# Feed-forward on four-bit levels: one operation for both tiles of a batch, Silu on ScalarE, the weights quantized in two passes

## The chip, the cores and the metric

One Trainium2 chip, one core. The time is device microseconds (us) of one execution. The kernel before takes 4241.09 us, the median of three runs that lie between 4234.27 and 4243.06 us.

## The reference

The kernel computes a block of four layers on an input of 16 batches of 256 tokens with 128 features. Each layer is an attention and a feed-forward, each behind a layer norm with a shift and a scale per batch, and each added to x through a gate per batch. The change touches one of the eight parts, the feed-forward of layer 1:

```python
h = _layernorm(x) * (1 + cb) + sb            # x: [16, 256, 128]
gate = fp4_linear(h, w_gate)                 # w_gate, w_up: [352, 128]
y = fp4_linear(h, w_up)
x = x + gb * fp4_linear(silu(gate) * y, w_down)   # w_down: [128, 352]

def fp4_linear(x, w): return einsum('bsk,nk->bsn', fp4_quant_dequant(x), fp4_quant_dequant(w))

def fp4_quant_dequant(x):                    # blocks of 16 along the last dimension
    scale = max(max(abs(xb)) / 6, 1e-12)     # one per block
    idx = searchsorted([0.25, 0.75, 1.25, 1.75, 2.5, 3.5, 5.0], abs(xb / scale))
    return [0, 0.5, 1, 1.5, 2, 3, 4, 6][idx] * sign(xb) * scale
```

So every operand of the three products, weights and activations alike, goes through the same quantization by blocks of 16.

## The kernel before

x lies in SBUF for the whole run. The parts are stages that run one after the other, each a block of programs for the five engines, with a barrier behind it. The weights of the next stage are loaded by SyncE during the present one. The stage of the change is built by `LevelsFfn`; `layer1_ffn` puts it together.

A batch is 256 tokens, that is two tiles of 128 tokens (QT = 2). The stage first quantizes its weights, in `begin_vector` with `begin_scalar` and `begin_tensor`, and then runs a software pipeline of depth 3 over the 16 batches (`all_turns`): 18 turns, of which turns 2 to 15 are full. In a full turn the newest batch (k = 0) is normed and its h quantized and turned, the batch before it (k = 1) goes through the inner layer, and the one before that (k = 2) through the product with w_down and the addition to x. The first three turns and the last ones are written out, the rest is a loop with two turns in its body.

The order of the work in a turn is a list written by hand, `ORDERS["f1"]`. Every engine walks the same list and does its own share of each step, in that order; what an engine does not take part in costs it nothing. Semaphores carry the data dependences. A `Ring` is a set of PSUM banks with a semaphore for full and one for free. A `Chain` makes VectorE wait for the completion of its own last instruction where the next one reads what that wrote (`chain.link`).

The quantization is the class `Quant` and does not change. On one tensor of so many columns it is, on VectorE: `vector_top`, a reduction over blocks of 16 and three small operations (scale, reciprocal, a factor), one value per block; `vector_unit`, the division, as a product of full width; on ScalarE `scalar`, an Abs and a Relu of full width; and on VectorE again `vector_levels`, three operations of full width, which wait for ScalarE's two. The wide operations take as many columns as the tensor has: 256 for h of a batch, 352 for one tile of the inner layer, 384 for a padded weight matrix.

In the inner layer of one batch (k = 1) each tile goes by itself: TensorE multiplies for the gate and for the up projection (L2186), each into a bank of its own; ScalarE computes tanh(gate / 2) out of PSUM (L2227); VectorE computes (tanh + 1) * gate (L2289) and the product with up (L2293), which is twice the silu product, and the missing factor 0.5 comes in at the end, in `finish` (L2306). Then `top`, `unit`, `levels` of that tile by VectorE and ScalarE, and TensorE turns the quantized tile by three transposes (L2193), whose result ScalarE copies out in two operations (L2234, L2235). TensorE's share of a turn is, by the list: gate and up of tile 0, gate and up of tile 1, the twelve matmuls of `out` (L2201), the two transposes of h (`(0, "turned")`, L2178), the three and three of the inner layer.

The weights are three passes on one set of buffers: gate, up, down. A pass is top, unit, levels on VectorE, three transposes by TensorE, and a copy of the result by VectorE (L2256 for gate and up, L2258 and L2259 for down); each pass starts when the one before has been copied.

Of the kernel before, what the change touches and what calls it, by code (L numbers as in the profile page):

```python
# [13 lines left out]
P = 128  # L14
# [466 lines left out]
class Attention:  # L481
# [44 lines left out]
    def finish_x(self, dve, chain, tail, turn, qt, bank):  # L526
# [848 lines left out]
def weights_of_levels(w, dram, res):  # L1375
    w.raw = [w.put(by_tile(dram["L1_ffn_w_gate"]), 3, D), w.put(by_tile(dram["L1_ffn_w_up"]), 3, D), w.put(dram["L1_ffn_w_down"], 352)]
    w.rows = w.put(row_of(res["mod_dram"]), BATCH, 2, D)
    w.pairs[-1] = (w.rows.rearrange("p b n d -> p (b n d)"), row_of(res["mod_dram"]))
# [733 lines left out]
class LevelsFfn:  # L2112
# [4 lines left out]
    def __init__(self, s, nc, res, w):  # L2117
# [4 lines left out]
        self.quantized = s.sb("quantized", [P, 3 * D])  # L2122
# [4 lines left out]
        self.tanh, self.gated = s.sb("tanh", [P, QT, I]), s.sb("gated", [P, QT, I])  # L2127
# [7 lines left out]
        self.ahead, self.started, self.tanh_ready = s.sem("ahead"), s.sem("started"), s.sem("tanh_ready")  # L2135
        self.hq_ready, self.hiddenq_ready = s.sem("hq_ready"), s.sem("hiddenq_ready")
        self.chained = [s.sem(f"chained{k}") for k in range(3)]
        self.links = {0: Norm.ROW_LINKS + Quant.LINKS, 1: QT * Quant.LINKS, 2: 1}
        self.b0 = {"vbank": [self.hq_turned.banks[0], self.outs.banks[0]]}
        for name in ("vbank_full", "vbank_read", "chained", "quantized_ready"):  # L2140
            self.b0[name] = s.sem("w_" + name)
        self.weights = [(self.raw[0][:, :, :].rearrange("p t d -> p (t d)"), 3 * D),
                        (self.raw[1][:, :, :].rearrange("p t d -> p (t d)"), 3 * D), (self.raw[2][:, :], I)]
# [4 lines left out]
    def shares(self, turn):  # L2148
        return (Share(self.gates, turn, {1: QT}), Share(self.ups, turn, {1: QT}), Share(self.turned, turn, {1: QT}),
                Share(self.hq_turned, turn, {0: 1}), Share(self.outs, turn, {2: 1}))  # L2150
# [6 lines left out]
    def begin_tensor(self, pe):  # L2157
        turns = Turns(self.b0)
        for n in range(3):
            pe.wait_ge(self.b0["quantized_ready"], n + 1)  # L2160
            bank = turns.fill(pe)
            for t, (r0, rows) in enumerate(self.parts):
                if n < 2:
                    mm = pe.transpose(bank[:, r0:r0 + rows], self.quantized[0:rows, t * D:(t + 1) * D],
                                      self.res["ident"][0:rows, 0:rows])
                else:
                    mm = pe.transpose(bank[0:rows, t * P:(t + 1) * P], self.quantized[:, r0:r0 + rows], self.res["ident"][:, :])
            turns.full(mm)

    def tensor(self, pe, turn):  # L2170
        gates, ups, turned, hq_turned, outs = self.shares(turn)
        for k, kind, *at in in_turn(self.order(), turn):
# [7 lines left out]
            elif kind == "in":  # L2180
                t, = at
# [24 lines left out]

    def begin_scalar(self, act):
        act.wait_ge(self.started, 1)
        for n in range(3):
            self.of_weights.scalar(act, self.nc, self.below[:, 0:1], self.weights[n][1], n + 1)  # L2210
        for ring in (self.hq_turned, self.turned):
            ring.start(act)

    def scalar(self, act, turn):
        _, _, turned, hq_turned, _ = self.shares(turn)
        I = self.I
        for k, kind, *at in in_turn(self.order(), turn):
# [6 lines left out]
            elif kind == "in":  # L2224
                t, = at
                act.wait_ge(self.gates.full, b * QT + t + 1)
                self.nc.scalar.activation(self.tanh[:, t, :], self.gates.banks[t][:, 0:I], ACT.Tanh,  # L2227
                                          scale=0.5).then_inc(self.tanh_ready, 1)
            elif (k, kind) == (1, "unit"):
                self.of_hidden[at[0]].scalar(act, self.nc, self.below[:, 0:1], I, b + 1)  # L2230
# [8 lines left out]
    def begin_vector(self, dve):  # L2239
        I, b0 = self.I, self.b0  # L2240
# [4 lines left out]
        turns = Turns(b0)  # L2245
        chain = Chain(dve, b0["chained"], 0, 0)
        for n in range(3):
            src, cols = self.weights[n]
            if n:
                turns.settled(dve)  # L2250
            self.of_weights.vector_top(dve, chain, src, cols)
            self.of_weights.vector_unit(dve, src, cols)
            self.of_weights.vector_levels(dve, chain, self.quantized[:, 0:cols], cols, n + 1).then_inc(b0["quantized_ready"], 1)
            bank = turns.take(dve)
            if n < 2:
                ins = dve.tensor_copy(self.w_in[:, n, :], bank[:, 0:I])  # L2256
            else:
                dve.tensor_copy(self.w_down[:, 0:2, :].rearrange("p t d -> p (t d)"), bank[:, 0:2 * P])  # L2258
                ins = dve.tensor_copy(self.w_down[0:I - 2 * P, 2, :], bank[0:I - 2 * P, 2 * P:3 * P])  # L2259
            turns.read(ins)  # L2260
        turns.settled(dve)
        for ring in (self.gates, self.ups, self.outs):
            ring.start(dve)

    def vector(self, dve, turn):
        gates, ups, _, _, outs = self.shares(turn)
        chains = {k: Chain(dve, self.chained[k], turn.batch(k), self.links[k]) for k in turn.live}
        I, res = self.I, self.res
        for k, kind, *at in in_turn(self.order(), turn):
# [15 lines left out]
            elif kind == "hidden":  # L2285
                t, = at
                bank = gates.take(dve)
                dve.wait_ge(self.tanh_ready, b * QT + t + 1)
                gates.emptied(dve.scalar_tensor_tensor(out=self.gated[:, t, :], in0=self.tanh[:, t, :], scalar=1.0,  # L2289
                                                       in1=bank[:, 0:I], op0=ALU.add, op1=ALU.mult))  # L2290
                gates.settled(dve)
                bank = ups.take(dve)
                ups.emptied(dve.tensor_tensor(self.hidden[:, t, :], bank[:, 0:I], self.gated[:, t, :], ALU.mult))  # L2293
                ups.settled(dve)
            elif kind == "top":
                self.of_hidden[at[0]].vector_top(dve, chain, self.hidden[:, at[0], :], I)
            elif kind == "unit":
                self.of_hidden[at[0]].vector_unit(dve, self.hidden[:, at[0], :], I)
            elif kind == "levels":
                t, = at  # L2300
                self.of_hidden[t].vector_levels(dve, chain, self.hiddenq[:, t, :], I, b + 1).then_inc(self.hiddenq_ready, 1)
# [1400 lines left out]
```

## Time and profile before

| | us |
|---|---|
| median of three runs | 4241.09 |
| the profiled execution | 4243.5 |
| its span, first to last instruction | 4241.6 |
| the stage of the change, first reduction to last addition to x | 282.1 |
| of it the weights | 19.4 |
| of it turns 3 to 15, thirteen turns | 207.5 |

The profile is one execution. Outside the span lie 1.9 us. The stage runs from 2195.47 to 2477.60 us of the span. Over the whole span TensorE is busy for 82%, VectorE for 73%, ScalarE for 51% of the time, but these are means over eleven stages with different limits, and what the change is worth is read from its own stage. A row of the timeline gives start, duration, engine, line, operation and names; `x2` after a row means two instructions merged into it. In brackets stands the idle time of the engine ahead of it, with what ended it.

### The profile page before, as it was taken

The page shows a single profiled execution, that of the slowest core. Times are in us where ns is not written, and L with a number is a line of the kernel's source. Part 1 is how long each engine was busy: PE and PEld are TensorE (multiplying, and loading weights), DVE is VectorE, ACT ScalarE, POOL GpSimd, SP SyncE. Part 2 cuts the span into 40 slices and gives each one's busy share as a digit, 9 for nine tenths or more (in the row PEclk, how much of TensorE's full clock was granted, in tenths as well). Part 3 has the DMA queues.
Part 4 walks back from the last instruction along what each step waited for, and adds up shares of the span by engine and source line. Part 5 has one row for each costly group of instructions (what it writes and reads, how often), then busy time and mean ns, then how long its engine had stood idle before and what let it go on. Part 6 is the DMA issues. An engine that isn't in the chain of part 4 may idle for free. (4 is left out here: it accounts for less than half of the span.)

```text
span 4241.6 us, 98937 instructions
## 1 busy us (share of the span) xinstructions
PE 3464.4 (82%) x35845; PEld 2417.8 (57%) x35845; DVE 3104.5 (73%) x7365; ACT 2156.4 (51%) x4430; POOL 382.2 (9%) x340
## 2 busy tenths in 40 slices
PE   5899999899899989999964456899779987677776
PEld 3555555555688856767653344566556656444444
DVE  5777777776699946666658877888568876777766
ACT  2666666666577634444433333677337761344431
POOL 1000000000000000000000001333013310100000
PEclk6999999999999979999987778999989999788888
DMA  3000000000100000000000000000000000000000
GB/s 102 3 4 4 4 4 4 5 4 4 37 0 0 0 36 2 2 2 2 2 15 0 0 23 0 16 0 0 14 6 1 0 3 0 17 3 3 3 2 20
DMA packets 30854, 36.77 MB, mean 9 GB/s; under 512 B 14456, under 2 KB 24720, under 8 KB 29200
## 3 DMA queue, kind: packets, MB, share of 16 engines
q1 hardware_dynamic: 30480, 31.55, 2.4%
q8 instruction: 264, 4.33, 0.4%
q14 instruction: 110, 0.90, 0.1%
HBM read 27.39 MB, written 2.18 MB: 7 GB/s over the span
## 5 line engine op out<-in xcount | busy, mean ns | idle before, releaser
L1021 DVE TENSOR_REDUCE a_row_max<-a_to_dve_bank 128x4 f32<-128x1024 f32 (+1 forms) x512 | 625.3, 1221 | 155.0 <-PE a_to_dve_bank L810 140.0
L912 ACT ACTIVATE res_arena<-a_to_act_bank 128x1024 f32<-128x1024 f32 x384 | 385.5, 1024 | 271.3 <-PE a_to_act_bank L810 130.7
L828 PE MATMUL a_to_dve_bank<-a_kT,a_qT 64*128 64x256 bf16 (+1 forms) x2560 | 216.1, 267 | 61.2 <-DVE a_row_max L1021 55.2
L3162 ACT ACTIVATE w_probs<-w_scores_bank,w_shift,w_inverse 128x128 f32<-128x128 f32 x512 | 191.8, 484 | 131.9 <-DVE w_shift L3273 131.9
L1660 ACT ACTIVATE a_probs<-a_scores_bank,a_shift 128x256 f32<-128x256 f32 (+1 forms) x512 | 211.3, 452 | 90.3 <-DVE a_shift L1717 88.8
L866 PE MATMUL a_outs<-res_arena,a_v 128*32 128x128 f32 x6144 | 252.4, 291 | 1.2 <-ACT a_featured L921 0.9
L1670 ACT COPY a_probsT<-a_turned_bank 128x512 f32<-128x512 f32 x192 | 116.6, 607 | 246.0 <-PE a_turned_bank L1584 245.9
L3190 POOL TENSOR_TENSOR w_inverse<-w_total,w_power 128x16 f32<-128x16 f32 x64 | 184.5, 2901 | 442.7 <-DVE w_total L3236 442.7
L847 PE MATMUL a_to_act_bank<-a_qT,a_kT 64*128 64x128 bf16 (+1 forms) x1792 | 206.9, 309 | 17.3 <-issue 12.1
L866 PEld LDWEIGHTS a_outs<-res_arena,a_v 128*32 128x32 f32 x6144 | 156.3, 114 | 83.9 <-issue 60.1
L903 ACT COPY a_qT<-a_to_act_bank 128x2048 bf16<-128x2048 bf16 (+1 forms) x96 | 151.7, 1581 | 64.3 <-PE a_to_act_bank L758 64.1
L828 PEld LDWEIGHTS a_to_dve_bank<-a_kT,a_qT 64*128 64x128 bf16 x2560 | 83.5, 97 | 163.7 <-DVE a_row_max L1021 106.3
L912 ACT ACTIVATE a_probs<-a_to_act_bank 128x1024 f32<-128x1024 f32 x128 | 131.2, 1025 | 78.2 <-PE a_to_act_bank L847 38.3
L1699 DVE TENSOR_TENSOR a_qk<-a_proj_bank,res_arena 128x512 f32<-128x512 f32 x128 | 88.4, 690 | 97.6 <-PE a_proj_bank L1560 97.4
L246 POOL TENSOR_TENSOR a_rstd<-a_var,a_power 128x2 f32<-128x2 f32 x64 | 44.8, 700 | 1265.3 <-DVE a_var L220 1265.2
L810 PE MATMUL a_to_dve_bank<-res_paired 64*128 64x256 bf16 (+2 forms) x1536 | 154.1, 280 | 0.0
L1560 PE MATMUL a_proj_bank<-a_hT,res_arena 128*128 128x256 f32 x512 | 145.8, 410 | 6.7 <-DVE a_qk L1699 5.5
L2779 ACT ACTIVATE f_up_raw<-f_ups_bank,f_b_up 128x256 f32<-128x256 f32 x256 | 109.4, 492 | 79.3 <-PE f_ups_bank L2733 79.3
L921 ACT COPY a_featured<-a_outs 128x512 f32<-128x512 f32 x160 | 94.0, 588 | 107.9 <-PE a_outs L866 107.9
L1715 DVE TENSOR_REDUCE a_row_max<-a_scores_bank 128x4 f32<-128x1024 f32 (+1 forms) x96 | 117.2, 1221 | 38.6 <-PE a_scores_bank L1627 37.8
L2742 PE MATMUL f_downs_bank<-res_arena,f_hidden 128*128 128x128 f32 x1024 | 137.0, 279 | 10.1 <-DVE f_hidden L2878 10.1
L3029 PE MATMUL w_proj_bank<-res_arena,w_hT 128*128 128x512 f32 x256 | 137.6, 648 | 8.7 <-DVE w_hT L2939 8.7
(388 smaller groups left out, 8706.6 us busy)
## 6 DMA issues: line engine op xcount, KB each, us to landing
res_gate<-gates SPq DMA_DIRECT2D x8, 1024.0 KB, 7.4
a_qT<-a_maxT SPq DMA_DIRECT2D x192, 8.0 KB
a_qT<-a_maxT SPq DMA_DIRECT2D x192, 2.0 KB
res_arena<-in_L_gate_up SPq DMA_DIRECT2D x1, 2048.0 KB
res_arena<-mod_rows SPq DMA_DIRECT2D x1, 2048.0 KB, 7.2
out<-res_x SPq DMA_DIRECT2D x1, 2048.0 KB, 8.7
cst_wmod<-in_L_wmod SPq DMA_DIRECT2D x4, 384.0 KB, 4.4
res_arena<-in_L_w SPq DMA_DIRECT2D x1, 1536.0 KB, 6.4
```

The source lines that it names most:

```text
L810: mm = pe.matmul(out, self.res["half_ident"][r, n, :], self.res["half_masks"][r, 2 * which + n:2 * which + n + 1, cols].broadcast_to([64, ...
L828: mm = pe.matmul(bank[:, c:c + w], self.qT[slot][r, row + u, qt * P:(qt + 1) * P], self.kT[slot][r, (row + u) // a.sets, 0:w], start=(u == ...
L847: mm = pe.matmul(out, self.kT[slot][r, head, keys], self.qT[slot][r, 4 * c + u:4 * c + u + units, queries], start=(u == 0), stop=True, ski ...
L866: mm = pe.matmul(self.outs[32 * u:32 * u + 32, col:col + P], self.v[slot][:, kb, 2 * head + half, :], self.probs[n % 4][:, half, u * P:(u ...
L903: to_act.emptied(self.nc.scalar.copy(self.qT[turn.slot(k, 3)][:, self.pack_rows * m:self.pack_rows * (m + 1), t * P:(t + 1) * P], bank[:, ...
L912: to_act.emptied(self.nc.scalar.activation(self.probs[exps % 4][:, :, :].rearrange("p a q -> p (a q)"), bank[:, :], ACT.Exp, scale=self.a. ...
L1021: to_dve.emptied(dve.tensor_reduce(self.row_max[:, qt, :, row:row + units], bank[:, :].rearrange("p (a u k) -> p a u k", a=2, u=units), AX ...
L1560: mm = pe.matmul(bank[:, i * TOK:(i + 1) * TOK], self.w[:, n * P:(n + 1) * P], self.hT[:, :], start=(i == 0), stop=True, skip_group_check= ...
L1660: ins = self.nc.scalar.activation(self.probs[n % 2][:, c, i * w:(i + 1) * w], bank[:, c * 512 + i * w:c * 512 + (i + 1) * w], ACT.Exp, bia ...
L3029: proj.filled(pe.matmul(bank[:, :], self.hT[slot][:, self.SPANS[t]], self.w[:, c * self.INNER:(c + 1) * self.INNER], start=True, stop=True))
L3162: ins = self.nc.scalar.activation(self.probs[t][:, c, g, :], scored[:, at_bank:at_bank + P], ACT.Exp, bias=self.shift[:, t, c, g:g + 1], s ...
L3190: pool.tensor_tensor(self.inverse[slot][:, t, :, :].rearrange("p c h -> p (c h)"), self.total[slot][:, t, :, :].rearrange("p c h -> p (c h ...
```

## The change

It has four parts. Both tiles of the inner layer (k = 1) are handled in single operations of 704 columns: one set of `Quant` buffers with 704 columns in place of two with 352, and the rings `gates` and `ups` have one double bank each in place of two single ones (TensorE still issues one matmul per tile and weight, into its half). The tanh, the operation that follows it on VectorE and the factor 0.5 are replaced by one Silu of ScalarE that reads both halves of the gates' double bank. The list is reordered. The weights are quantized in two passes, gate and up as one tensor of 768 columns with buffers of their own, and down with its own; ScalarE copies gate and up out of PSUM.

```diff
     "f1": [
-        (0, "stats"), (0, "centre"), (1, "in", 0), (1, "hidden", 0), (1, "in", 1), (1, "top", 0), (0, "h"),
-        (1, "hidden", 1), (1, "unit", 0), (1, "top", 1), (0, "top"), (1, "unit", 1), (0, "unit"), (1, "levels", 0),
-        (2, "out"), (0, "levels"), (0, "turned"), (1, "levels", 1), (2, "finish"), (1, "turned", 0),
+        (0, "stats"), (0, "centre"), (1, "in"), (0, "h"), (0, "top"), (1, "hidden"), (0, "unit"), (2, "out"),
+        (1, "top"), (1, "unit"), (2, "finish"), (0, "levels"), (0, "turned"), (1, "levels"), (1, "turned", 0),
         (1, "turned", 1)],
...
-        self.of_h, self.of_hidden = Quant(s, "qh", TOK), [Quant(s, f"qi{t}", I) for t in range(QT)]
-        self.of_weights = Quant(s, "qw", 3 * D)
-        self.gates, self.ups, self.turned = Ring(s, "gates", 2), Ring(s, "ups", 2), Ring(s, "turned", 2)
+        self.of_h, self.of_hidden = Quant(s, "qh", TOK), Quant(s, "qi", QT * I)
+        self.of_weights = [Quant(s, "qw", 6 * D), Quant(s, "qd", I)]
+        self.gates, self.ups, self.turned = Ring(s, "gates", 1, width=2), Ring(s, "ups", 1, width=2), Ring(s, "turned", 2)
...
@@ tensor: a step "in", and what the transposes wait for
                 for n, ring in enumerate((gates, ups)):
                     bank = ring.fill(pe)
-                    ring.filled(pe.matmul(bank[:, 0:self.I], self.hqT[turn.slot(k, 2)][:, t * P:(t + 1) * P], self.w_in[:, n, :],
-                                          start=True, stop=True))
+                    for t in range(QT):
+                        mm = pe.matmul(bank[:, t * 512:t * 512 + self.I], self.hqT[turn.slot(k, 2)][:, t * P:(t + 1) * P],
+                                       self.w_in[:, n, :], start=True, stop=True)
+                    ring.filled(mm)
             elif (k, kind) == (1, "turned"):
                 t, = at
-                pe.wait_ge(self.hiddenq_ready, b * QT + t + 1)
+                pe.wait_ge(self.hiddenq_ready, b + 1)
...
@@ begin_scalar, begin_vector: the weights
+        for quant, (_, cols) in zip(self.of_weights, self.weights):
+            quant.scalar(act, self.nc, self.below[:, 0:1], cols, 1)
+        for n, ring in enumerate((self.hq_turned, self.turned)):
+            act.wait_ge(self.w_turned, n + 1)
+            self.nc.scalar.copy(self.w_in[:, n, :], ring.banks[0][:, 0:self.I]).then_inc(self.w_ready, 1)
...
+        for quant, (src, cols) in zip(self.of_weights, self.weights):
+            quant.vector_top(dve, chain, src, cols)
+            quant.vector_unit(dve, src, cols)
+        for quant, quantized, (_, cols) in zip(self.of_weights, ..., self.weights):
+            quant.vector_levels(dve, chain, quantized, cols, 1).then_inc(self.quantized_ready, 1)
...
@@ scalar: a step "in"
-                act.wait_ge(self.gates.full, b * QT + t + 1)
-                self.nc.scalar.activation(self.tanh[:, t, :], self.gates.banks[t][:, 0:I], ACT.Tanh,
-                                          scale=0.5).then_inc(self.tanh_ready, 1)
+                bank = gates.take(act)
+
+                act.wait_ge(self.ups.free, b + 1)
+                gates.emptied(self.nc.scalar.activation(self.gated[:, :, :], self.both(bank), ACT.Silu))
...
@@ vector: a step "hidden", and "finish"
-                gates.emptied(dve.scalar_tensor_tensor(out=self.gated[:, t, :], in0=self.tanh[:, t, :], scalar=1.0,
-                                                       in1=bank[:, 0:I], op0=ALU.add, op1=ALU.mult))
-                gates.settled(dve)
                 bank = ups.take(dve)
-                ups.emptied(dve.tensor_tensor(self.hidden[:, t, :], bank[:, 0:I], self.gated[:, t, :], ALU.mult))
+                dve.wait_ge(self.gates.free, b + 1 + 1)
+                ups.emptied(dve.tensor_tensor(self.hidden[:, :, :], self.both(bank), self.gated[:, :, :], ALU.mult))
                 ups.settled(dve)
...
-                for t in range(QT):
-                    ins = dve.scalar_tensor_tensor(out=self.scratch[:, t, :], in0=bank[:, t * P:(t + 1) * P], scalar=0.5,
-                                                   in1=g, op0=ALU.mult, op1=ALU.mult)
-                outs.emptied(ins)
+                outs.emptied(dve.tensor_tensor(self.scratch[:, :, :], bank[:, 0:TOK].rearrange("p (t d) -> p t d", t=QT),
+                                               g.unsqueeze(1).broadcast_to([P, QT, D]), ALU.mult))
```

The steps `top`, `unit` and `levels` of k = 1 call the same methods of `Quant` as before, once with 704 columns. The three raw weight matrices are loaded in another order into the same space, by as many transfers.

## Rows read from the trace of the kernel before

**Rows 1.** Windows of the stage: stretch, its length, busy time by engine, granted clock.
```profile
2195.47:2214.91 19.44, 2.60 (x9) 1.48 (x9) 11.82 (x31) 3.36 (x6) 0.00 (x0) 0.50 0.23 75
2214.91:2252.77 37.86, 12.96 (x43) 8.40 (x43) 30.80 (x95) 11.06 (x26) 2.19 (x3) 0.64 0.00 0
2252.77:2460.27 207.50, 95.50 (x364) 67.11 (x364) 181.59 (x535) 69.52 (x170) 10.34 (x13) 0.71 0.00 0
2460.27:2477.60 17.33, 10.92 (x41) 7.95 (x41) 10.92 (x30) 5.09 (x14) 0.00 (x0) 0.70 0.00 1
```

**Rows 2.** Timeline around the start of one full turn, three engines.
```profile
2332.63 0.52 DVE L2107 TENSOR_TENSOR f_hiddenq<-f_qi_level,f_qi_scale 128x352 f32<-128x352 f32 x1
...
2333.21 0.90 PE L2193 MATMUL f_turned_bank<-res_ident,f_hiddenq 128*128 128x128 f32 x3 [0.23 <-DVE f_hiddenq L2107]
...
2333.90 1.38 PE L2186 MATMUL f_gates_bank<-f_w_in,f_hqT 128*128 128x352 f32 x2
...
2334.29 0.49 DVE L213 BATCH_NORM_STATS2 f_stats<-res_x 128x6 f32 x2
...
2335.40 0.80 POOL L246 TENSOR_TENSOR f_rstd<-f_var,f_power 128x2 f32<-128x2 f32 x1 [15.14 <-DVE f_var L220]
...
2338.56 0.61 DVE L238 SCALAR_TENSOR_TENSOR f_h<-f_centred,f_rstd,res_arena 128x128 f32<-128x128 f32 x2 [0.24 <-DVE f_qi_inverse L2086]
...
2342.16 0.42 DVE L2083 TENSOR_REDUCE f_qh_top<-f_h 128x16 f32<-128x256 f32 x1
...
2343.32 0.52 DVE L2090 TENSOR_TENSOR f_qi_unit<-f_hidden,f_qi_inverse 128x352 f32<-128x352 f32 x1
```

**Rows 3.** Timeline of TensorE in three turns and in the stage's end.
```profile
2379.37 0.69 PE L2178 MATMUL f_hq_turned_bank<-res_ident,f_hq 128*128 128x128 f32 x2 [7.84 <-DVE f_hq L2107]
...
2382.82 0.88 PE L2186 MATMUL f_ups_bank<-f_w_in,f_hqT 128*128 128x352 f32 x2
...
2384.73 1.50 PE L2201 MATMUL f_outs_bank<-f_w_down,f_hiddenT 128*128 128x128 f32 x12
...
2427.78 0.69 PE L2178 MATMUL f_hq_turned_bank<-res_ident,f_hq 128*128 128x128 f32 x2 [8.49 <-DVE f_hq L2107]
...
2432.38 1.38 PE L2186 MATMUL f_gates_bank<-f_w_in,f_hqT 128*128 128x352 f32 x2
2433.55 1.12 PE L2186 MATMUL f_ups_bank<-f_w_in,f_hqT 128*128 128x352 f32 x2
...
2470.53 0.55 PE L2193 MATMUL f_turned_bank<-res_ident,f_hiddenq 128*128 128x128 f32 x3 [3.67 <-DVE f_hiddenq L2107]
2472.09 0.90 PE L2193 MATMUL f_turned_bank<-res_ident,f_hiddenq 128*128 128x128 f32 x3 [1.01 <-DVE f_hiddenq L2107]
2473.61 2.93 PE L2201 MATMUL f_outs_bank<-f_w_down,f_hiddenT 128*128 128x128 f32 x12 [0.62 <-ACT f_hiddenT L2235]
```

**Rows 4.** Groups by form, VectorE and ScalarE.
```profile
L2289 DVE SCALAR_TENSOR_TENSOR f_gated<-f_tanh,f_gates_bank 128x352 f32<-128x352 f32 x32 | 16.7, 520 | 9.2 <-ACT f_tanh L2227 5.1 <-DVE f_h L238 1.3 <-DVE f_centred L231 1.3
L2083 DVE TENSOR_REDUCE f_qi_top<-f_hidden 128x22 f32<-128x352 f32 x32 | 16.5, 515 | 0.5
L1021 DVE TENSOR_REDUCE a_row_max<-a_to_dve_bank 128x4 f32<-128x1024 f32 x384 | 468.9, 1221 | 109.4 <-PE a_to_dve_bank L810 94.8 <-PE a_to_dve_bank L828 11.3
L2097 ACT ACTIVATE f_qi_over<-f_qi_size,f_below 128x352 f32<-128x352 bf16 x32 | 18.8, 588 | 1.0
```

**Rows 5.** Timeline of VectorE in the first pass over the weights.
```profile
2198.67 0.56 DVE L2104 SCALAR_TENSOR_TENSOR f_qw_level<-f_qw_over,f_qw_unit 128x384 f32<-128x384 f32 x1 [1.30 <-ACT f_qw_over L2097]
...
2201.36 0.53 DVE L2256 COPY f_w_in<-f_hq_turned_bank 128x352 f32<-128x352 f32 x1 [0.94 <-PE f_hq_turned_bank L2164]
```

**Rows 6.** Groups of ScalarE: the table load of stage 2, a group of one.
```profile
L2763 ACT ACT_TABLE_LOAD x1 | 1.3, 1283 | 14.9 <-DVE f_lowered L2834 14.9
```

**Rows 7.** Timeline of ScalarE around the table load of the third stage.
```profile
1530.34 1.28 ACT L1660 ACT_TABLE_LOAD   x1 [52.03 <-DVE a_shift L1717]
1531.64 0.37 ACT L1660 ACTIVATE a_probs<-a_scores_bank,a_shift 128x128 f32<-128x128 f32 x1
```

More of the change, by code:

```diff
@@ L1375, in weights_of_levels @@
 def weights_of_levels(w, dram, res):
-    w.raw = [w.put(by_tile(dram["L1_ffn_w_gate"]), 3, D), w.put(by_tile(dram["L1_ffn_w_up"]), 3, D), w.put(dram["L1_ffn_w_down"], 352)]
+    w.raw = [w.room(2, 3, D), w.put(dram["L1_ffn_w_down"], 352)]
+    w.pairs += [(w.raw[0][:, n, :, :], by_tile(dram[f"L1_ffn_w_{x}"])) for n, x in enumerate(("gate", "up"))]
     w.rows = w.put(row_of(res["mod_dram"]), BATCH, 2, D)
@@ L2148, in shares @@
     def shares(self, turn):
-        return (Share(self.gates, turn, {1: QT}), Share(self.ups, turn, {1: QT}), Share(self.turned, turn, {1: QT}),
+        return (Share(self.gates, turn, {1: 1}), Share(self.ups, turn, {1: 1}), Share(self.turned, turn, {1: QT}),
                 Share(self.hq_turned, turn, {0: 1}), Share(self.outs, turn, {2: 1}))
@@ L2157, in begin_tensor @@
     def begin_tensor(self, pe):
[L2158 to L2161, printed above, removed]
+        pe.wait_ge(self.quantized_ready, 1)
+        for n, bank in enumerate((self.hq_turned.banks[0], self.turned.banks[0])):
             for t, (r0, rows) in enumerate(self.parts):
[L2163 to L2168, printed above, removed]
+                mm = pe.transpose(bank[:, r0:r0 + rows], self.quantized[0][0:rows, n, t * D:(t + 1) * D],
+                                  self.res["ident"][0:rows, 0:rows])
+            mm.then_inc(self.w_turned, 1)
+        pe.wait_ge(self.quantized_ready, 2)
+        for t, (r0, rows) in enumerate(self.parts):
+            mm = pe.transpose(self.outs.banks[0][0:rows, t * P:(t + 1) * P], self.quantized[1][:, r0:r0 + rows], self.res["ident"][:, :])
+        mm.then_inc(self.w_turned, 1)
+        pe.wait_ge(self.w_ready, 2)
+        pe.wait_ge(self.down_ready, 1)
     def tensor(self, pe, turn):
@@ L2203, in tensor, with flat, both @@
                 outs.filled(mm)
+    def flat(self, tile):
+        return tile[:, :, :].rearrange("p t n -> p (t n)")
+    def both(self, bank):
+        return bank[:, :].rearrange("p (t n) -> p t n", t=QT)[:, :, 0:self.I]
     def begin_scalar(self, act):
         act.wait_ge(self.started, 1)
-        for n in range(3):
-            self.of_weights.scalar(act, self.nc, self.below[:, 0:1], self.weights[n][1], n + 1)
-        for ring in (self.hq_turned, self.turned):
+        for quant, (_, cols) in zip(self.of_weights, self.weights):
[3 more added lines that the diff above has]
+            self.nc.scalar.copy(self.w_in[:, n, :], ring.banks[0][:, 0:self.I]).then_inc(self.w_ready, 1)
+        act.wait_ge(self.w_ready, 2)
+        for ring in (self.hq_turned, self.turned, self.gates):
             ring.start(act)
     def scalar(self, act, turn):
-        _, _, turned, hq_turned, _ = self.shares(turn)
+        gates, _, turned, hq_turned, _ = self.shares(turn)
         I = self.I
@@ L2244, in begin_vector @@
         self.norm.start(dve)
[L2245 to L2262, printed above, removed]
+        chain = Chain(dve, self.w_chained, 0, 0)
+        for quant, (src, cols) in zip(self.of_weights, self.weights):
+            quant.vector_top(dve, chain, src, cols)
+            quant.vector_unit(dve, src, cols)
+        for quant, quantized, (_, cols) in zip(self.of_weights, (self.quantized[0][:, :, :].rearrange("p n d -> p (n d)"),
+                                                                 self.quantized[1][:, :]), self.weights):
+            quant.vector_levels(dve, chain, quantized, cols, 1).then_inc(self.quantized_ready, 1)
+        bank = self.outs.banks[0]
+        dve.wait_ge(self.w_turned, 3)
+        dve.tensor_copy(self.w_down[:, 0:2, :].rearrange("p t d -> p (t d)"), bank[:, 0:2 * P])
+        dve.tensor_copy(self.w_down[0:I - 2 * P, 2, :], bank[0:I - 2 * P, 2 * P:3 * P]).then_inc(self.down_ready, 1)
+        dve.wait_ge(self.down_ready, 1)
+        for ring in (self.ups, self.outs):
             ring.start(dve)
     def vector(self, dve, turn):
-        gates, ups, _, _, outs = self.shares(turn)
+        _, ups, _, _, outs = self.shares(turn)
         chains = {k: Chain(dve, self.chained[k], turn.batch(k), self.links[k]) for k in turn.live}
```

32 lines of the change are left out of this document (12 added, 20 removed).

## The prediction

> **What bounds the kernel now.** The kernel is a string of stages with a barrier behind each, so I read its own stage and nothing of the means over the span. The windows of the stage come first [rows 1]: 19.44 us of weights, then the pipeline. In turns 3 to 15, thirteen turns in 207.50 us (15.96 each), VectorE is busy for 181.59 us, TensorE for 95.50, ScalarE for 69.52. The reader is to see that VectorE's 2.0 us of idle per turn are spread over small gaps behind its own results, so it is the bound, and that TensorE's mean granted clock is 0.71, so it works partly at the lower level (1.2 GHz) and has time to spare. Second comes the timeline around the start of a turn [rows 2], for the distance between the last `levels` of one turn and the first product of the next: this is cover that TensorE and ScalarE have now and that the new list takes away. Third TensorE's own timeline [rows 3], for its pace at both clocks, since the question is who is late once VectorE has less to do.
>
> **VectorE's work in a full turn.** An operation at 352 columns takes 0.515 to 0.525 us and one at 1024 columns 1.22 us [rows 4], on a double PSUM bank at that, so 1.05 ns a column and 0.15 us for each operation: at 704 columns 0.89. A link of the chain adds 0.035. The bounds for 704 are 0.84 (704/1024 of the wide row) and 1.05 (two narrow ones); I take 0.89, as the two rows lie on one line. Per turn:
> - The two `gated` operations go: 2 x (0.520 + 0.035) = 1.11.
> - `hidden`: 2 x 0.56 become 0.93, so 0.19. `top`: the reduction saves 0.18, the three small operations run once and not twice, 0.55. `unit` 0.08. `levels`: six operations become three and the wait for ScalarE's Relu of h (about 0.2, since h is now handed over earlier) goes, 0.65. Together 1.65.
> - `finish`: two operations become one, 0.1.
> That is 2.9, so 15.96 becomes 13.1 if nobody is late.
>
> **What is late next.** Call T0 the end of the last `levels` of a turn (2333.15 in [rows 2]). VectorE then does the statistics, waits for GpSimd's rstd, which ends 1.91 behind the start of the statistics (2334.29 to 2336.20), then h, 0.61 + 0.04, and top of h, 1.16 (2342.16 to 2343.32) [rows 2]. Before, `finish` stood between T0 and the statistics and products came tile by tile; now the statistics follow T0 at once, and VectorE reaches `hidden` at T0 + 3.7, in the turn behind the loop's edge some 0.5 later: T0 + 3.9.
> TensorE now has all six transposes of the inner layer behind T0, where it had three. Three take 0.69 (2333.21 to 2333.90 [rows 2]), so the first product starts at T0 + 0.06 + 1.38 = 1.44. The order is gate, gate, up, up. At the lower clock two products start 1.17 apart (2432.38 to 2433.55) and one is there 1.38 + 0.04 after its start [rows 3]: the last up is there at 1.44 + 3 x 1.17 + 1.42 = T0 + 6.4. The clock rises on the way. Counted from a turn's first transpose, with TensorE at work nearly without a break, it rose in 3.6 to 4.0 us in the quickest turn (2379.37, with the product at 2382.82 already partly fast) and in some 6.3 in the slowest (2427.78, the product at 2433.55 partly slow); over the 15 turns the mean is about 5.0. From T0 + 0.06 that is a rise at T0 + 5.05, and what is left of the 6.4 goes at twice the pace: T0 + 5.7, with 5.0 and 6.4 as bounds. Silu needs the gates alone, there at T0 + 4.05; at 704 columns it takes between 0.59 and 1.18 (one and two of ScalarE's rows at 352 [rows 4]) and is done by 5.3. So a new wait of VectorE for `f_ups_bank`, about 1.8 us in every turn, eats most of the 2.9.
> Behind it the turn goes on for 13.1 - 3.9 = 9.2 us by VectorE's work, or 8.95 when I add up `hidden` 0.93, unit of h 0.33, `top` 1.87, `unit` 0.80, `finish` 1.0, levels of h 1.27, `levels` 2.75; I take 9.05. Nothing else is late in it: ScalarE's Abs and Relu at 704 (0.87 each, between 0.59 and 1.18) end 1.8 behind `unit`, and `finish` with levels of h cover 2.2 (at 1.18 each VectorE would wait 0.2); `out`, twelve matmuls of 1.50 or at the lower clock 2.93 [rows 3], starts some 5.7 behind T0 and is wanted at 9.7.
> The turn: 5.7 + 9.05 = 14.75, so 1.2 less. Thirteen turns: -15.7. TensorE's two-bank rings cost nothing: the bank of turn n is read 9 us ahead of the fill of turn n + 1.
>
> **The turns at the ends.** Turn 0 has no inner layer. Turn 1: the products come one behind the other as now, Silu and its table load (below) are there 0.5 after the last up; then VectorE has only h's levels to cover ScalarE's 1.8. I work out T0 at 2235.95 where it is 2237.46: -1.5. Turn 2 takes 15.3 now (the rest of the 37.86 [rows 1]): -0.6. The last two turns take 17.33 [rows 1]. There one tile of the inner layer has covered the waits of the other; in one pass it is 5.7 + 0.93 + 1.87 + 0.89, ScalarE's 1.8 bare, 2.75 of levels: 14.0, then six transposes and the copies, 2.3, the twelve matmuls at the lower clock, 2.93, and `finish`, 1.0: 20.2, so +2.9. This is the one place where the wide operations lose.
>
> **The weights**, 19.44 now with VectorE busy for 11.82 [rows 1]. The remaining 7.6 are three waits for ScalarE (1.30 in [rows 5]) and three for the transposes (0.94), and links. Afterwards: five wide operations at 768 columns (0.95, the same line) for ten of 0.556, -0.8; three small ones fewer, -0.5; two copies of 0.53 on ScalarE beside `levels` of down, -1.1; ScalarE's pair at 768 takes 1.9, and top and unit of down, 1.75, stand beside it, the pair of down beside the wide levels: of three waits 0.2 stays, -3.5; one of three waits for TensorE stays, at the end, -1.9; links, -0.3. Sum -8.1. If the first pair were not covered, it would be -6.4.
>
> **The table of ScalarE.** Tanh, Abs and Relu have no table load in this stage, Silu may need one. Where a stage has a function outside the loaded set, there is a single load of 1.283 us, also in the stage of the experts, which mixes Sigmoid with Relu and Identity in a loop [rows 6]; and the next activation starts 1.30 after the load's start [rows 7]. So I count one load in turn 1 (it is in the -1.5) and one in the next stage at its first Exp, on that stage's path at its start: +1.0, between 0 (if Silu's set holds Exp) and 1.3. The Trainium skill (ScalarE: Activation LUTs, What ACT_TABLE_LOAD costs) states about 2.66 us for every switch, the load and a drain of 1.38. The rows show no such drain between the load and its activation; by the page's figure the two loads would make the sum 2 to 3 us worse. The same page (Table sets: the hidden batching unit) says that relu, copy and abs are in every set, by which no turn needs a second load.
>
> **Sum.** -8.1 - 1.5 - 0.6 - 15.7 + 2.9 + 1.0 = -22.0. The profiled execution took 4243.5, which is 2.4 above the median; the same step from the median gives 4219.
>
> **Rivals.**
> - The clock stays up: TensorE's pause is shorter now (from T0 + 7.2 to the transposes of h at T0 + 12, before 8 us). Then the last up is there at about T0 + 3.4, VectorE never waits, and a turn is 13.1: 2.9 x 13 in place of 15.7, and some 2.5 at the ends, so 4195. Against it: at the end of the stage, 3.67 behind the last matmul three transposes still take 0.55, and 1.01 of idle later 0.90 [rows 3]. The new pauses are 4.8 and 2, so like these. 0.06.
> - Half the gain: ScalarE's and VectorE's wide operations at their upper bounds (6 x 0.16 and 0.2 a turn), or the clock rising late in each turn (T0 + 6.4, 0.7 a turn). Then 13 turns gain 0 to 7: 4227 to 4234. For it: the spread of the rise is wide. Against it: the straight line of the rows. 0.17.
> - The change does not do what it says: Silu's set lacks Abs or Relu, and the table is switched twice a turn, between gates' wait and Silu and ahead of the Abs of h. By the rows (1.30 each) Silu is ready at T0 + 4.05 + 1.30 + 0.8 = 6.15, so +0.4 a turn, and the second load fits under `hidden` and unit of h: -16, 4225. This goes to the other side once a switch holds ScalarE for more than 2.4 us: Silu then ends beyond T0 + 7.3, which costs 1.6 x 14 = 22, and every further 0.1 costs 1.4. At 2.7 us a switch the time is 4245. For it: nothing shows that the set has all three. Against it: one load per stage in a loop of mixed functions [rows 6], no gap behind a load [rows 7]. 0.06, a third of it beyond the point. The Trainium skill's 2.66 for a switch is what would carry it there.
>
> **How the numbers follow.** My forecast, 4210 to 4226, has 0.68; the clock 0.06; half the gain 0.17; the switches 0.06; 0.03 for what I don't see, either side. A measurement of this kernel can tell about 0.2%, 8.5 us, so same is 4232.6 to 4249.6: it takes 0.05 of the half gain, 0.02 of the switches and 0.01 of the rest; slower takes 0.02 of these two. Faster 0.90, same 0.08, slower 0.02; as an unseen wait in a hand-made list costs more often than it pays, I say 0.88, 0.08, 0.04. The range leaves the clock's case and the far end of the half gain out: 4203 to 4231.
>
> **What would show it.** The stage from 282.1 to about 259. In the waits: `f_hidden` for `f_ups_bank`, 1 to 2.5 us in each turn; turns of 14.0 to 15.4; the 704-column operations at 0.89; the weights at 11.3; two table loads more; the stage's last two turns longer by 3. I am wrong if VectorE waits for `f_gated` in place of the ups (Silu is late), for Relu ahead of `levels`, or not at all.

## The result, and the profile after

The changed kernel takes 4209.03 us, the median of four runs (4205.92 to 4209.45), beside 4242.08 (4234.27 to 4243.39) of the kernel before on the same chip: a ratio of 0.992, with a 95% interval of 0.9908 to 0.9931, 33 us faster. The prediction was 22 us faster, at 4219. Time of this kernel is read in stages, from the first small memset of a stage to that of the next. The profiled executions differ by 34.3 us of span (4241.6 and 4207.3). Of this, 26.9 lie in the stage of the change (286.15 to 259.27 by the memsets, 282.13 to 255.24 by the windows), 6.7 in a stage whose code the change does not touch, and 0.7 in all the others together.

The windows of the stage in the changed kernel; the columns and the stretches are those of [rows 1]: the weights, turns 0 to 2, thirteen turns, the last two.

```profile
2195.21:2206.39 11.18, 2.34 (x9) 1.57 (x9) 9.32 (x22) 3.65 (x6) 0.00 (x0) 0.52 0.40 130
2206.39:2242.64 36.25, 14.17 (x40) 8.52 (x40) 26.94 (x75) 11.10 (x20) 2.18 (x3) 0.64 0.00 0
2242.64:2431.30 188.66, 94.08 (x364) 67.00 (x364) 149.71 (x378) 62.29 (x130) 10.30 (x13) 0.74 0.00 0
2431.30:2450.45 19.15, 10.58 (x44) 8.35 (x44) 7.75 (x13) 4.56 (x11) 0.00 (x0) 0.68 0.00 1
```

VectorE has 31.9 us less to do in the thirteen turns (181.59 to 149.71), but they are only 18.8 shorter. It now stands idle for 39.0 us where it stood idle for 25.9. Its waits in these turns (engine, tile and line, who ended the wait; total us, times, longest):

```profile
DVE f_hidden L2292 <- PE f_ups_bank L2184: 22.1, 13, 2.7
DVE f_h L238 <- POOL f_rstd L246: 5.7, 13, 0.4
DVE res_x L2307 <- DVE f_scratch L2303: 1.9, 12, 0.2
DVE f_qh_level L2104 <- DVE res_x L2307: 1.7, 6, 0.5
```

So the wait for the ups (the results of the up projection, `f_ups_bank`) is there in every turn, 1.70 us in the mean. The timeline around the start of two turns shows where it comes from; it answers to [rows 2]:

```profile
2328.51 0.89 DVE L2107 TENSOR_TENSOR f_hiddenq<-f_qi_level,f_qi_scale 128x704 f32<-128x704 f32 x1
2329.32 0.48 DVE L213 BATCH_NORM_STATS2 f_stats<-res_x 128x6 f32 x2
2329.53 1.54 PE L2192 MATMUL f_turned_bank<-res_ident,f_hiddenq 128*128 128x128 f32 x6 [2.04 <-DVE f_hiddenq L2107]
2330.86 2.56 PE L2184 MATMUL f_gates_bank<-f_w_in,f_hqT 128*128 128x352 f32 x4
2333.21 2.49 PE L2184 MATMUL f_ups_bank<-f_w_in,f_hqT 128*128 128x352 f32 x4
2333.45 0.76 ACT L2237 ACTIVATE f_gated<-f_gates_bank 128x704 f32<-128x704 f32 x1 [1.81 <-PE f_gates_bank L2184]
2335.80 0.89 DVE L2292 TENSOR_TENSOR f_hidden<-f_ups_bank,f_gated 128x704 f32<-128x704 f32 x1 [2.65 <-PE f_ups_bank L2184]
...
2344.03 0.89 DVE L2107 TENSOR_TENSOR f_hiddenq<-f_qi_level,f_qi_scale 128x704 f32<-128x704 f32 x1
2345.06 1.54 PE L2192 MATMUL f_turned_bank<-res_ident,f_hiddenq 128*128 128x128 f32 x6 [2.04 <-DVE f_hiddenq L2107]
2348.74 1.56 PE L2184 MATMUL f_ups_bank<-f_w_in,f_hqT 128*128 128x352 f32 x4
2350.39 0.89 DVE L2292 TENSOR_TENSOR f_hidden<-f_ups_bank,f_gated 128x704 f32<-128x704 f32 x1 [1.73 <-PE f_ups_bank L2184]
```

The last `levels` ends at 2329.40, and TensorE has six transposes and then four products in front of it (the trace counts two matmuls for a product, hence x4 for the gates of both tiles). The first turn runs them nearly all at the lower clock, the ups in 2.49; in the second the clock rises ahead of the ups, which take 1.56. The wait follows, 2.65 and 1.73. Silu is not in the way: it ends 1.6 us ahead of `hidden` in the first turn.

The wide operations, as groups (count, busy us, mean ns of one):

```profile
L2107 DVE TENSOR_TENSOR f_hiddenq<-f_qi_level,f_qi_scale 128x704 f32<-128x704 f32 x16 | 14.3, 892 | 0.5
L2083 DVE TENSOR_REDUCE f_qi_top<-f_hidden 128x44 f32<-128x704 f32 x16 | 14.1, 879 | 0.0
L2097 ACT ACTIVATE f_qi_over<-f_qi_size,f_below 128x704 f32<-128x704 bf16 x16 | 14.1, 882 | 0.5
L2237 ACT ACTIVATE f_gated<-f_gates_bank 128x704 f32<-128x704 f32 x16 | 12.1, 757 | 26.2 <-PE f_gates_bank L2184 26.2
```

### The profile page after: what moved, and what is told of

Read it like the earlier page. It is cut to its first block and busy times, and to the rows that moved or that the text cites. A ratio compares the mean times of both kernels' runs of the same rounds, so it can differ in the third digit from the quotient of the medians.

```text
span 4207.3 us, 98481 instructions
## 1 busy us (share of the span) xinstructions
PE 3462.6 (82%) x35845; PEld 2418.0 (57%) x35845; DVE 3057.0 (73%) x7163; ACT 2147.7 (51%) x4384; POOL 381.0 (9%) x340
## 5 line engine op out<-in xcount | busy, mean ns | idle before, releaser
L890 ACT CAST a_packed_q<-a_misc_bank 128x1536 bf16<-128x1536 f32 (+1 forms) x64 | 61.3, 958 | 164.8 <-PE a_misc_bank L735 164.6
```

## The experiments

All are compared with the kernel before on the same chip. Where a stage is given without a window it is the time from its first memset to the next stage's. Of the four parts of the change, the weights and Silu were run apart; the operations of 704 columns and the new list were not, so what each of these two is worth is open.

**The weights alone.** The kernel before with only the two-pass quantization of the weights, the rest as it was.

```diff
-        self.quantized = s.sb("quantized", [P, 3 * D])
+        self.quantized = [s.sb("quantized", [P, 2, 3 * D]), s.sb("quantized_down", [P, self.I])]
...
+        for n, ring in enumerate((self.hq_turned, self.turned)):
+            act.wait_ge(self.w_turned, n + 1)
+            self.nc.scalar.copy(self.w_in[:, n, :], ring.banks[0][:, 0:self.I]).then_inc(self.w_ready, 1)
```

> The kernel before with one part of the change alone: the weights quantized in two passes. My theory puts 8.3 us on this part (19.44 us before the first statistics, 11.18 in the changed kernel), and nothing of it is given back by the turns, whose work is the same: the stage 274 us where it was 282.1, the time 8 below before. A rival, that the turns give it back or that part of the gain came from a shorter wait elsewhere, expects 3 or less. The small-head attention of layer 3, whose code no edit touches, took 463.1 us in the profile of before and 456.4 in that of the changed kernel: if this is the spread of that stage from one execution to the next, its length here is any value between; if it belongs to the new inner layer, it is 463 here.

Measured 4233.16, ratio 0.9976 (0.9967 to 0.9984), 10.4 us faster. The first statistics of the pipeline come 11.7 us behind the stage's start where they came 19.9 behind it: the weights alone are 8.2 shorter, and their term of -8.1 holds. The stage went from 286.15 to 279.04, 7.1 less, so the turns, whose code is the same, gave 1.1 back: the unchanged turns are longer by some 0.1 every second time. Of the rest of the gain 2.5 lie in the stage of the small heads (below).

**Silu taken back.** The changed kernel with tanh on ScalarE and the gated operation, 704 columns wide, on VectorE; the 0.5 is put into w_down.

```diff
-                gates.emptied(self.nc.scalar.activation(self.gated[:, :, :], self.both(bank), ACT.Silu))
+                act.wait_ge(self.gates.full, b + 1)
+                self.nc.scalar.activation(self.tanh[:, :, :], self.both(self.gates.banks[0]), ACT.Tanh,
+                                          scale=0.5).then_inc(self.tanh_ready, 1)
...
+                gates.emptied(dve.scalar_tensor_tensor(out=self.gated[:, :, :], in0=self.tanh[:, :, :], scalar=1.0,
+                                                       in1=self.both(bank), op0=ALU.add, op1=ALU.mult))
```

> The changed kernel, but with tanh(gate / 2) on ScalarE and (tanh + 1) * gate on VectorE, at 704 columns, in place of Silu; the factor 0.5 goes into w_down once. This brings back an operation of 0.89 us on VectorE in every turn. My theory: VectorE has waited for the up projection in each turn (32.1 us over 16), and the operation goes into this wait; it costs 0 in the turns where the clock rises late and 0.5 where it rises early, some +5 over the stage, and -1 in the next stage, since both table loads are gone: 2 to 6 us above the changed kernel. The rival, that VectorE is still what bounds the turn, expects 16 x 0.93 = +15 us.

Measured 4209.85, ratio 0.9925 (0.9913 to 0.9937), against 0.992 (0.9908 to 0.9931) with Silu: no difference that these runs tell. 14.9 us of work came back to VectorE (16 x 0.93), and the stage grew by 5.1 (259.27 to 264.36). VectorE's waits in the stage, of this kernel and then of the changed one:

```profile
DVE f_gated L2292 <- ACT f_tanh L2235: 21.5, 16, 4.8
DVE f_hidden L2296 <- PE f_ups_bank L2184: 1.9, 5, 0.6
```

```profile
DVE f_hidden L2292 <- PE f_ups_bank L2184: 32.1, 16, 4.9
```

The ups' 32.1 us of the whole stage have become 21.5 for the tanh, with 1.9 left for the ups behind them: the waits took in 8.7 of the 14.9. The stage's +5.1 is what was expected of it (+5, and not the rival's +15); the 2 to 6 expected of the whole kernel did not show in the medians. The next stage was to gain 1 with both table loads gone and gained nothing (169.1 against 168.5). As the list stands, the part of the change that looks largest, one function for two operations, is worth 5 us by the trace and nothing that the medians show.

**TensorE kept busy.** The changed kernel with ten matmuls of 352 columns more in each turn, on data that is there, into banks that are filled anew afterwards: seven ahead of the transposes of h, three ahead of those of the inner layer.

```diff
+                if 1 in turn.live:
+                    self.fill_up(pe, bank, self.BEFORE_H)     # 7
                 pe.wait_ge(self.hq_ready, b + 1)
...
+                if t == 0:
+                    self.fill_up(pe, bank, self.BEFORE_HIDDEN)  # 3
                 pe.wait_ge(self.hiddenq_ready, b + 1)
```

> The changed kernel with idle work on TensorE: 7 matmuls of 352 columns behind the product with w_down and 3 between the transposes of h and those of the inner layer, into banks that are free then, their result overwritten. They fill TensorE's two pauses of 4.8 and 2 us. My theory: the wait for the up projection is there because TensorE starts each turn at the lower clock; with the clock held up the last product is there at T0 + 3.4, VectorE does not wait, a turn is 12.8 us in place of 14.5, and the kernel is 20 to 26 us faster than the changed one. A rival, that the clock does not matter and the wait is of the order alone: no gain, and if the clock falls all the same, the filling work comes late (1.17 us each in place of 0.59) and costs up to 50 us.

Measured 4184.63, ratio 0.986 (0.9846 to 0.9874), 24 us under the changed kernel; the stage is 233.19, 26.1 less. A window of the loop, first here and then in the changed kernel:

```profile
2250.00:2400.00 150.00, 127.67 (x554) 84.01 (x554) 134.02 (x339) 54.69 (x117) 9.50 (x12) 1.00 0.00 0
```

```profile
2250.00:2400.00 150.00, 72.70 (x280) 51.70 (x280) 118.81 (x300) 49.94 (x103) 7.97 (x10) 0.74 0.00 0
```

The granted clock is 1.00 where it was 0.74, that is the 2.4 GHz level throughout, VectorE works for 134 of 150 us and not 119, and the wait for the ups is 5.5 us in two places, turn 1 and the last one with an inner layer. A turn is 12.85 in the mean, where it was 14.51. TensorE does more work and the kernel is faster: in this list the lower clock is what makes the ups late.

**The products a turn's end earlier.** The changed kernel with the step "in" moved ahead of the last `levels`, as a step of the newest batch.

```diff
-        (0, "stats"), (0, "centre"), (1, "in"), (0, "h"), (0, "top"), (1, "hidden"), (0, "unit"), (2, "out"),
-        (1, "top"), (1, "unit"), (2, "finish"), (0, "levels"), (0, "turned"), (1, "levels"), (1, "turned", 0),
-        (1, "turned", 1)],
+        (0, "stats"), (0, "centre"), (0, "h"), (0, "top"), (1, "hidden"), (0, "unit"), (2, "out"),
+        (1, "top"), (1, "unit"), (2, "finish"), (0, "levels"), (0, "turned"), (0, "in"), (1, "levels"),
+        (1, "turned", 0), (1, "turned", 1)],
```

> The changed kernel with one step moved: the four products of the inner layer and Silu stand at the end of the turn that quantized h, behind its transposes and ahead of VectorE's last levels, in TensorE's pause of 2 us, not at the start of the next turn behind the six transposes. My theory: the last product is there at T0 + 3.5 at the lower clock all through, when VectorE has just done top of h (T0 + 3.7); the wait of 2.0 us a turn goes to nearly nothing, a turn is 12.8 us: 22 to 28 us faster than the changed kernel. The rival: the wait comes back elsewhere, since the six transposes and the product with w_down are later by 2 us, and finish waits for f_outs or levels for ScalarE: under 10 us of gain.

Measured 4183.92, ratio 0.9857 (0.9844 to 0.9869): the fastest kernel here, level with the one before it and without its added work, and 25 us under the changed kernel; the stage is 234.27, 25.0 less. Its timeline, and its row of the same window of the loop:

```profile
2330.70 2.71 PE L2184 MATMUL f_gates_bank<-f_w_in,f_hqT 128*128 128x352 f32 x4 [0.46 <-ACT f_hqT L2232]
2331.26 0.89 DVE L2107 TENSOR_TENSOR f_hiddenq<-f_qi_level,f_qi_scale 128x704 f32<-128x704 f32 x1
2333.21 1.79 PE L2184 MATMUL f_ups_bank<-f_w_in,f_hqT 128*128 128x352 f32 x4
2335.93 0.89 DVE L2292 TENSOR_TENSOR f_hidden<-f_ups_bank,f_gated 128x704 f32<-128x704 f32 x1
```

```profile
2250.00:2400.00 150.00, 87.73 (x324) 56.69 (x324) 134.05 (x340) 54.12 (x115) 9.51 (x12) 0.76 0.00 0
```

The gates still start at the lower clock (2.71), but they start while VectorE is at `levels`, so the ups are there 0.9 ahead of `hidden`, which has no bracket: nothing was waited for. The wait for the ups is left in two places, the first and the last turn with an inner layer, 6.6 us together. The granted clock of the window is 0.76, so it is not the clock that cured it. These are two cures for two different parts of one delay, and each by itself takes the whole of it inside the loop: the turns are 12.85 in both kernels, since VectorE is the bound once the ups are 1.7 us earlier.

**Silu taken back where nobody is late.** The same edit as in the second experiment, on the kernel with the products earlier.

> The kernel of e4_in_ahead, where the wait for the ups is gone, but with tanh on ScalarE and the gated operation of 704 columns back on VectorE, as in e2_tanh. If VectorE is now the bound of the turn, the 0.89 + 0.04 that Silu took from it come back bare in every turn: 16 batches by 0.93 less the small waits that are left (6.6 in two places), so +12 to +15 against e4_in_ahead, 4196 to 4199, and turns of 13.7 where they are 12.8. The rival: Silu's part is worth as little as it was in e2_tanh (+0.8), because something else than VectorE's work sets the turn; then 4184 to 4186.

Measured 4190.48, ratio 0.9878 (0.9862 to 0.9895). The stage grew by 11.6 (234.27 to 245.82) and the turns from 12.85 to 13.73; VectorE waits for the tanh only twice, 3.6 us together. The medians are 6.6 apart, and 9 by the two ratios (0.9878 against 0.9857), so both the stage and the time stay under the +12 to +15 that was expected, and the median lies between that and the rival's 4184 to 4186. What decides between them is the stage and its turns. In the profiled executions the spans are 8.2 apart, less than the stage's 11.6: one stage that no edit touches took 363.1 in this one and 369.5 in the other. So the work that Silu takes from VectorE is worth 0.9 a turn, as it was costed, once no wait stands behind it: 11.6 in the stage here, 5.1 in the list of the change.

**Both kernels once more.** No edit.

> The kernel before once more, for a second profile. If the 6.7 us that lie in the attention of the small heads of layer 3 (463.1 before, 456.4 after) are spread from execution to execution, this stage takes another value here, between 455 and 464. If the change causes them, it takes 463 again.

> The changed kernel once more, for a second profile. If that stage's length is spread, it is anything between 455 and 464 here; if the change causes it, 456 to 457 again. The feed-forward's own stage stays within 1.5 us of 255.2, the weights 11.2 and thirteen turns 188.7 of it.

The second profiles took 4244.9 and 4213.5. The stage of the change is 286.09 and 259.70, 26.4 apart. The attention of the small heads of layer 3, which has the same code in both kernels, took 463.07 and 463.14 before, 456.36 and 456.35 after. So this difference is no spread from execution to execution. In the profile of before VectorE stops in the loop of that stage between two instructions of the statistics, with no releaser ("issue"); first before, twice, then after at the place of the first stop (the statistics of the eighth batch, 172.5 us into the stage):

```profile
3800.39 0.28 DVE L213 BATCH_NORM_STATS2 a_stats<-res_x 128x6 f32 x1
3802.16 0.29 DVE L213 BATCH_NORM_STATS2 a_stats<-res_x 128x6 f32 x1 [1.49 <-issue]
...
3885.62 0.29 DVE L213 BATCH_NORM_STATS2 a_stats<-res_x 128x6 f32 x1 [1.46 <-issue]
```

```profile
3771.62 0.48 DVE L213 BATCH_NORM_STATS2 a_stats<-res_x 128x6 f32 x2
```

Before has three such stops, 4.6 us together, and so has its second profile (they last 1.4 to 1.7); after has none. The other 2.1 of the 6.7 belong to no single wait. The kernel with the weights alone has none at this place, but four short ones ahead of a reduction (2.0 us together), and the stage takes 460.54. What the kernels without the stops have in common so far is a VectorE program with fewer instructions ahead of this stage.

**VectorE's program shifted.** The kernel before with 8, and with 24, memsets of one column more on VectorE at the start of the feed-forward's stage, into a small buffer of that stage's own.

```diff
+        for n_pad in range(8):                            # 24 in the second run
+            dve.memset(pad[:, n_pad:n_pad + 1], 0.0)
```

> The kernel before with eight memsets of one column more on VectorE at the start of the feed-forward's stage, nothing else: they cost about 0.5 us there. In both profiles of the kernel before, VectorE stands still three times for 1.4 to 1.7 us in the attention of the small heads of layer 3, ahead of a statistics instruction, with nothing that the profile shows to wait for; in each kernel with the whole change this stage is 6.7 us shorter and has no such stall, though its code is the same. Theory: the place of the loop in VectorE's program decides (the change makes the program ahead of it shorter). Then a shift by eight instructions changes the stalls: the stage takes 456 to 461 where it takes 463.1, and the time falls by up to 6, if this shift happens to reach a good place. The rival: it hangs on something else of the change (buffers' addresses, the state that the stage before leaves); then the stage stays at 463.1 and the time is 0.5 above before.

> The same with 24 memsets (about 1.5 us). By the theory of the place the stage of the small heads takes another value again, anything from 456 to 464, and need not be as in e6_pad8; by the rival it stays at 463.1, and the time is 1.5 above before.

Measured 4233.97, ratio 0.9982 (0.9973 to 0.9991), and 4237.53, ratio 0.9992 (0.9983 to 1.0001). The stage of the small heads takes 456.34 and 456.35, and no stop of 1.5 us is left. The place of the stop in the kernel with eight memsets:

```profile
3797.68 0.48 DVE L213 BATCH_NORM_STATS2 a_stats<-res_x 128x6 f32 x2
```

Eight useless instructions make the kernel before 7 us faster. With 24 the stage gains as much, but the feed-forward's own stage is 1.3 longer, and the time is only 3.3 lower, which its interval does not tell from nothing. In these two runs nothing that is computed has changed, only the place of what follows in VectorE's program (and the addresses of the buffers that the feed-forward's stage lays out behind the new one; they are given back before the small heads). So 6.7 of the changed kernel's 34 us most likely come from where its VectorE program happens to lie, and not from anything that it computes: the stage takes the same 456.3 and has no stops. Why this one position is bad was not found out, and no run here looks at how instructions are fetched.

## Why the prediction was right, and where its sizes were off

The mechanism held: VectorE's work per turn fell, it waits for the ups in every turn, and the rival in which the clock stays up, the one with half the gain and the one with a table switched in every turn are all out. The number is less exact: 4209.03 is 10 under the forecast of 4219, inside the range of 4203 to 4231 and just outside the 4210 to 4226 given as most likely. 6.7 of the 10 come from a stage that the sum has no term for; without them the time would be near 4216. That the range still held with them is luck. By the steps of the sum, against the profiled executions:

| step | predicted | measured |
|---|---|---|
| weights | -8.1 | -8.3 |
| turns 0 to 2 | -2.1 | -1.6 |
| thirteen turns | -15.7 | -18.8 |
| last two turns | +2.9 | +1.8 |
| table load in the next stage | +1.0 | 0 |
| outside of these | 0 | -7.4 |

*Widths.* 0.89 us at 704 columns came out as 0.892 for products and 0.879 for the reduction. The Trainium skill (VectorE: DVE Perf Modes, the section on the TRN2 errata of SBUF-source operations) states (N + 151) / 0.96 ns for a float32 `tensor_tensor` add and checks it at 512 and 2048 columns; the estimate from it for 704 is 0.891 us, and the trace agrees, also with a PSUM operand (`hidden`, 0.892). Silu was bounded from 0.59 to 1.18 and takes 0.757. From the start of `hidden` to the end of the last `levels` a turn takes 9.1 (2335.80 to 2344.92); predicted 9.05. The saving with nobody late was put at 2.9 a turn; the two kernels without the wait show 3.1 (15.96 to 12.85).

*Turns 0 to 2.* Turn 2 became 0.6 shorter, as costed. Turns 0 and 1 became 1.0 shorter, costed at 1.5; what ended VectorE's wait there (2.91 in turn 1) was the ups, not Silu with its table load.

*The arrival of the last up.* This is the step with the largest miss, 3.1 us of the sum. Predicted T0 + 5.7 with 5.0 and 6.4 as bounds; measured 188.66 / 13 - 9.08 = T0 + 5.43 in the mean, with T0 + 6.40 in the first and T0 + 5.47 in the second turn shown. The places of TensorE's work were right (the gates start at T0 + 1.46; predicted 1.44), the mean rise of the clock was put too late: by the prediction's own formula 5.43 belongs to a rise at T0 + 4.5, not 5.05. It was read from turns that begin behind a pause of some 8 us [rows 3], where the pauses are now some 5 and 2 us (5.29 and 2.04 ahead of the second turn shown); that this is why the clock rises earlier is argued, no run sets the pause alone. The turns run in a pattern of four (15.5, 14.5, 14.2 and 13.8 long), so a mean over few turns misleads. The kernel that holds the clock up shows that the wait depends on it.

*VectorE's arrival*, given as T0 + 3.9: it is T0 + 3.75 (2335.80 less 2.65 of wait, from 2329.40), since the 0.5 at the loop's edge is gone. Before, the last instruction ahead of the edge waited for the addition to x; now a `levels` of 0.89 runs across it, and the statistics start 0.08 ahead of its end in every turn. It cost the sum nothing, because the ups come later anyway.

*The end of the stage.* +2.9 was its sum with the ups at T0 + 5.7; they came at T0 + 4.86 (2431.30 to 2436.16), 0.8 of the 1.1 missing. The bare wait for Relu, costed at 1.8, is 1.84, and the turned copies with `out` take 5.19, costed at 5.23:

```profile
2436.16 0.89 DVE L2292 TENSOR_TENSOR f_hidden<-f_ups_bank,f_gated 128x704 f32<-128x704 f32 x1 [4.86 <-PE f_ups_bank L2184]
...
2441.64 0.89 DVE L2104 SCALAR_TENSOR_TENSOR f_qi_level<-f_qi_over,f_qi_unit 128x704 f32<-128x704 f32 x1 [1.04 <-ACT f_qi_over L2097]
...
2449.57 0.42 DVE L2303 TENSOR_TENSOR f_scratch<-f_outs_bank,res_gate 128x256 f32<-128x256 f32 x1 [5.19 <-PE f_outs_bank L2200]
```

(Of the 1.84 between `unit` and `levels`, `finish` of the batch before fills the first 0.8, and 1.04 is idle.)

*The tables.* There are two loads more, as predicted, and neither costs time. Timeline of ScalarE in turn 1 and at the next stage's first Exp:

```profile
2213.89 0.37 ACT L2232 COPY f_hqT<-f_hq_turned_bank 128x256 f32<-128x256 f32 x1 [2.33 <-PE f_hq_turned_bank L2177]
2214.28 1.28 ACT L2237 ACT_TABLE_LOAD   x1
2217.07 0.76 ACT L2237 ACTIVATE f_gated<-f_gates_bank 128x704 f32<-128x704 f32 x1 [1.50 <-PE f_gates_bank L2184]
...
2463.57 1.28 ACT L1927 ACT_TABLE_LOAD   x1
2464.86 0.40 ACT L1927 ACTIVATE a_probs<-a_sizes,a_shift 128x128 f32<-128x128 f32 x1
```

The first load runs ahead of Silu's wait for the gates, and 1.50 us of that wait are left behind it. The second makes the first Exp 1.0 later from the stage's start (10.81 and not 9.82), but the second Exp was waiting for VectorE by 0.86 before, and the first reciprocal comes 15.69 and 15.66 behind the start: the delay is gone. That is the step which failed here: it followed the load to its own activation and not to what waited for that. The Trainium skill's figure for a switch (ScalarE: Activation LUTs, What ACT_TABLE_LOAD costs), 2.66 us, does not show here: as in [rows 7], the activation follows the load's 1.28 at once.

*Outside the sum* -6.7 lie in the stage of the small heads, where the place of VectorE's program is the likely cause, and -0.7 in all the rest. No view of the kernel before, read for its own stage, could have given that. The stops were to be seen in its waits over the whole span, and that they would go was not to be foreseen:

```profile
DVE a_stats L213 <- issue: 5.4, 7, 1.7
```

## What to carry to other kernels

Before an operation is taken from the bound engine, ask who will be late by then: here 2.45 us less of VectorE's busy time a turn made the turn 1.45 shorter, and moving one step of the list, the one that makes the late operand, was worth another 25 us, nearly as much as the whole change in its stage (26.9). Moving the producer ahead and keeping TensorE's clock up cure the same wait, and here either was enough. And a difference of some microseconds in a stage that nobody edited is to be looked for under "issue" in the waits; a few idle instructions ahead of it show whether a shift of the program takes it away.

## What the runs showed of the hardware

- The same code of a stage takes 463.1 us in both profiles of the kernel before and 456.1 to 456.8 in the eight of the changed kernel, its four variants and the kernel before with 8 or 24 memsets more; only the first two have the three stops. Between lies the kernel with the weights alone, 460.5.
- In the changed kernel's list, TensorE at a granted clock of 1.00 with ten matmuls more a turn makes the kernel 24 us faster than at 0.74 without them; with one step moved the same is had at 0.76.
- The table load of 1.28 us that ran ahead of Silu's wait cost nothing: the wait lasted 1.50 us longer.
